# A post-LN layer with inputs packed on the host and a new opening and first turn

### What does this kernel compute?

```python
def attn(x):                                   # x: (16, 256, 256)
    q = x @ Wq                                 # D = 64
    gate = softmax(x @ Wg)                     # 3 gates
    for i in range(3):
        k, v = x @ Wk[i], x @ Wv[i]
        w = sigmoid(decay_logits[i]) ** maximum(diff - 1, 0) * (diff > 0)
        blended += gate[..., i:i + 1] * ((q @ k.T) * w @ v)
    return blended @ Wo * out_scale

def ffn(x):
    h = silu(x @ w_gate) * (x @ w_up)          # 1024 wide
    return sparsify_2to4(h) @ w_down

x = layernorm(x + attn(x))
x = layernorm(x + ffn(x))
```

### What does the change do?

- The host packs the weights in the order in which SBUF holds them, and passes x a second time with tokens and width swapped (`x_t`). The kernel loads `x_t` into `xT_in`, and xT_high and xT_low read it there. TensorE no longer transposes x.
- The loads are spread over the queues of SyncE and ScalarE. Two of the copies that stack q and k of chunk 0 are issued from ScalarE.
- In the opening TensorE runs products on a tile of zeros (`keep_awake`), the first heads' blend moves from GpSimd to VectorE, and so does the low part of w_down. v of chunk 1 is computed ahead of turn 0.
- Turn 0 has its own order: each head of chunk 1 stands between two gate and up products; blend and projection of chunk 1 come after all eight of them. w_down is split within turn 0.
- The mask is read backwards by VectorE in place of being reversed by ScalarE.
- The hardware loop is replaced by turns written out one by one, and the scratch for dynamic DMA is set to 1024.

```diff
+    xt_v = x_t.rearrange("(c b) (k p) t -> c p k b t", b=CB, p=P)
...
+        xT_in = [sb(f"xT_in{k}", [P, KT, TOK], F32) for k in range(2)]
...
-            def xT(n, banks_used=True):
-                pe.wait_ge(x_loaded[n.par], n.half * 16 + 16)
...
-                for k in range(KT):
-                    turn_tiles(xin[n.par], k, xT_done)
...
+            def first_turn():
+                first_gate_up(0, False)
+                pe.wait_ge(v_ready, 2 * PAIRS)
+                scores(1, 0)
+                gate_up(0, 0, 1, False)
+                for m in (2, 3):
+                    retrieve(1, m - 2)
+                    scores(1, m - 1)
+                    gate_up(0, 0, m)
+                pe.wait_ge(wlo, 3 + 8)
+                for m in range(GRP):
+                    retrieve(1, m + 2)
+                    if m + 3 < HEADS:
+                        scores(1, m + 3)
+                    gate_up(0, 1, m)
+                down(0, 0, 0, False)
+                turn_blend(1)
+                down(0, 0, 1, False)
+                project(1)
+                qk(2)
+                down(0, 0, 2, False)
+                for k in range(KT):
+                    x1T(1, k)
+                down(0, 0, 3, False)
...
+            def keep_awake(count):
+                for _ in range(count):
+                    pe.matmul(ps_u[0][:], still[:, 0:P], still[:], start=True, stop=True)
+
+            pe.wait_ge(still_set, 1)
+            keep_awake(10)
+            pe.wait_ge(wlo, 1)
+            qk(0, False)
+            pe.wait_ge(wlo, 2)
+            v(0, ps_y)
+            keep_awake(4)
+            scores(0, 0, ps_g[0], 2)
+            keep_awake(1)
+            scores(0, 1, ps_g[1], 2)
+            pe.wait_ge(qk_lo, 2)
+            for u in range(HEADS):
+                keep_awake(1)
+                retrieve(0, u, ps_a[1 - u // NK], False)
+                if u + 2 < HEADS:
+                    scores(0, u + 2, ps_g[u % 2], 2)
+            qk(1, False, ps_u)
             pe.wait_ge(ident_step, 2)
-            xT(first_chunk, False)
...
+            turn_blend(0)
...
+            project(0, ps_y)
+            v(1, ps_g)
             for k in range(KT):
-                x1T(first_chunk, k)
...
+            first_turn()
+            for c in range(1, CHUNKS - 3):
+                turn(c)
```

More of the change, by code:

```diff
@@ L31, with seq_postln_kernel @@
 PAIRS = NT // 2
[L34 to L65, removed]
+def seq_postln_kernel(nc, x, x_t, w_qk, w_vg, w_o, w_gu, w_down, columns, out):
     x_v = x.rearrange("(c b) (n p) v -> c p (b n) v", b=CB, p=P)
     out_v = out.rearrange("(c b) (n p) v -> c p (b n) v", b=CB, p=P)
+    xt_v = x_t.rearrange("(c b) (k p) t -> c p k b t", b=CB, p=P)
     POW = NG * P
@@ L154, in seq_postln_kernel @@
         sum2, nmean2, ssq2, rstd2, shift2 = (sb(f"{n}2", [P, NT], F32) for n in ("sum", "nmean", "ssq", "rstd", "shift"))
+        still = sb("still", [P, 512], BF16)
         ps_g = [psum(f"ps_g{k}") for k in range(2)]
@@ L192, in seq_postln_kernel, with load_gate_up @@
         y_stored = [sem(f"y_stored{k}") for k in range(2)]
+        def load_gate_up(eng, g):
+            for w in range(2):
+                eng.dma_start(wgu_raw[:, g, w].rearrange("p k i -> p (k i)"), w_gu[g][:, w]).then_inc(wgu_in[g], 16)
         block = ctx.enter_context(nc.Block())
@@ L217, in store_y @@
             def store_y(c):
[L218 to L232, removed]
+                sp.wait_ge(y_ready, c * NT + NT)
+                sp.dma_start(out_v[c], x1[c % 2][:]).then_inc(y_stored[c % 2], 16)
+            sp.dma_start(cols[:], columns).then_inc(small_in, 16)
+            load_xT(0)
             sp.wait_ge(const_set, 1)
             sp.dma_start(powers_dram[:, 0:P], zeros[:]).then_inc(powers_out, 16)
+            load_xT(1)
             sp.wait_ge(dpow_ready, 1)
@@ L246, in _ @@
-            sp.dma_start(wd_raw, w_down.rearrange("(g p j) v -> p g j v", g=NG, j=GRP)).then_inc(wd_in, 16)
-            stack(number(1))
-            def turn(c):
[L250 to L254, removed]
+            for part, width in ((slice(0, P), P), (slice(P, SC), T)):
+                sp.dma_start(wmask[:, :, part],
+                             bass.AP(tensor=powers_dram.tensor, offset=powers_dram.offset,
+                                     ap=[[1, P], [POW + P, NK], [1, width]])).then_inc(mask_in, 16)
@@ new lines, in _ @@
+            sp.wait_ge(qk_lo, 1)
+            stack_q(0)
+            sp.wait_ge(qk_lo, 2)
+            stack_k12(0)
+            load_x(0)
+            load_gate_up(sp, 1)
+            load_x(1)
+            sp.dma_start(wd_raw[0], w_down[0]).then_inc(wd_in[0], 16)
+            sp.wait_ge(xT_lo, 2 * KT)
+            sp.dma_start(wd_raw[1], w_down[1]).then_inc(wd_in[1], 16)
+            load_xT(2)
+            stack(1)
+            def turn(c):
+                n = c + 1
+                load_xT(n + 2)
+                store_y(c - 1)
+                stack(n + 1)
+                sp.wait_ge(x1_ready, n * NT + NT)
+                load_x(n + 2)
@@ L256, in _ @@
+            sp.wait_ge(wd_lo, NG)
+            load_xT(3)
             sp.wait_ge(x1_ready, NT)
-            load_x(number(2))
-            stack(number(2))
+            load_x(2)
+            stack(2)
             sp.wait_ge(x1_ready, 2 * NT)
[L260 to L263, removed]
+            load_x(3)
+            for c in range(1, CHUNKS - 3):
+                turn(c)
+            store_y(CHUNKS - 4)
@@ L374, in turn @@
             def turn(c):
-                gate_softmax(following(c))
-                blend(following(c))
-                stats2(preceding(c))
-                norm2(preceding(c))
-                stats1(following(c))
-                norm1(following(c))
-            gate_softmax(number(0))
-            blend(number(0))
-            pool.wait_ge(wd_hi, 1)
-            pool.tensor_tensor(wd_l[:], wd_raw, wd_h[:].bitcast(F32), ALU.subtract).then_inc(wd_lo, 1)
-            stats1(number(0))
-            norm1(number(0), False)
-            gate_softmax(number(1))
-            blend(number(1))
-            stats1(number(1))
-            norm1(number(1), False)
-            over_chunks(pool, turn, 1, CHUNKS - 2)
+                gate_softmax(c + 1)
+                blend(c + 1)
+                stats2(c - 1)
+                norm2(c - 1)
+                stats1(c + 1)
+                norm1(c + 1)
+            gate_softmax(0)
+            stats1(0)
+            norm1(0, False)
+            gate_softmax(1)
+            blend(1)
+            stats1(1)
+            norm1(1, False)
+            for c in range(1, CHUNKS - 1):
+                turn(c)
             for k in range(2):
-                hs_low(number(CHUNKS - 2), 1, k)
-            stats2(number(CHUNKS - 2))
+                hs_low(CHUNKS - 2, 1, k)
+            stats2(CHUNKS - 2)
             halves = (slice(0, NT // 2), slice(NT // 2, NT))
@@ L523, in turn, with gate_up_high, down_high @@
                 if turn_more:
-                    qk_high(following(n), 0)
-                norm1(n, not first)
+                    qk_high(n + 1, 0)
+                norm1(n)
                 if turn_more:
-                    qk_high(following(n), 1)
+                    qk_high(n + 1, 1)
                 x1T_high(n)
+            def gate_up_high(g):
+                act.wait_ge(wgu_in[g], 32)
+                for w in range(2):
+                    for k in range(KT):
+                        high(wgu_h[:, g, w, k], wgu_raw[:, g, w, k], whi)
+            def down_high(g):
+                act.wait_ge(wd_in[g], 16)
+                high(wd_h[:, g].rearrange("p j v -> p (j v)"), wd_raw[g], wd_hi)
+            def first_turn():
+                for m in range(GRP):
+                    silu(0, 0, m)
+                    magnitude(0, 0, m, False)
+                for m in range(GRP):
+                    silu(0, 1, m)
+                    if m < NG:
+                        down_high(m)
+                hs_high(0, 0, 0)
+                hs_high(0, 0, 1)
+                for m in range(GRP):
+                    magnitude(0, 1, m)
+                bl_high(1)
+                blT_copy(1)
+                xT_high(2)
+                squares1(1)
+                qk_high(2, 0)
+                qk_high(2, 1)
+                norm1(1, False)
+                x1T_high(1)
             def last_turn(c):
-                p = preceding(c)
+                p = c - 1
                 silu(c, 0, 0)
@@ L593, in _ @@
-            x1T_high(number(0))
-            turn(number(0), first=True)
-            over_chunks(act, turn, 1, CHUNKS - 4)
-            turn(number(CHUNKS - 3))
-            turn(number(CHUNKS - 2), turn_more=False)
-            last_turn(number(CHUNKS - 1))
+            xT_high(1)
+            gate_up_high(0)
+            bl_high(0)
+            qk_high(1, 0, ps_u)
+            qk_high(1, 1, ps_u)
+            blT_copy(0)
+            gate_up_high(1)
+            squares1(0)
+            v_copy(1, ps_g)
@@ L601, in _ @@
```

(185 more changed lines are left out.)

435 lines of the change are left out of this document (213 added, 222 removed).

### What does the profiler show before the change?

One profiled execution on the slowest core, in us unless ns is written; L12 is line 12 of the kernel. 1 busy time (PEld: TensorE's weight loads), 2 busy tenths in 40 slices (PEclk: granted clock), 3 DMA queues, 4 the chain that ended last, 5 costly groups with the idle time before them and its releaser, 6 DMA issues.

```text
span 457.3 us, 7056 instructions
## 1 busy us (share of the span) xinstructions
PE 416.4 (91%) x2528; PEld 370.7 (81%) x2528; DVE 326.2 (71%) x552; ACT 202.1 (44%) x408; POOL 143.6 (31%) x207
## 2 busy tenths in 40 slices
PE   3692798899999999999999999999999999899970
PEld 3592587788898989898998989898989898788970
DVE  2358415678779795979687867878697958787980
ACT  3454531173507551564337350755166423644334
POOL 2305204012327213450426132622254053713005
PEclk9855689699999999999999999999999999999986
DMA  4950320006000430015001600142002300100002
GB/s 98 244 228 0 80 81 2 0 2 154 9 1 3 121 85 2 1 57 151 0 0 46 161 0 0 38 108 62 1 0 77 85 2 2 46 1 0 1 0 92
DMA packets 17934, 23.34 MB, mean 51 GB/s; under 512 B 4339, under 2 KB 13046, under 8 KB 17910
## 3 DMA queue, kind: packets, MB, share of 16 engines
q1 hardware_dynamic: 17910, 23.02, 18.4%
HBM read 8.33 MB, written 4.20 MB: 27 GB/s over the span
## 4 chain that ended last, share of the span: by engine, by line
PE 77%; DVE 9%; POOL 4%; ACT 3%; issue 2%; DMA 2%; SPq 2%; POOLq 0%; DVEq 0%; ACTq 0%
PE ps_g L872 6%; PE ps_g L873 6%; PE ps_g L874 6%; PE ps_u L872 6%; PE ps_u L873 6%; PE ps_u L874 6%; PE ps_y L1000 5%; PE ps_y L1002 5%; PE ps_y L1001 5%; PE ps_a L920 4%; PE ps_a L878 3%; PE ps_a L872 3%; PE ps_a L873 3%; PE ps_a L874 3%; PE ps_a L938 3%; PE ps_a L937 3%
## 5 line engine op out<-in xcount | busy, mean ns | idle before, releaser
L447 ACT ACTIVATE sil_all<-ps_g 128x512 f32<-128x512 f32 x64 | 38.0, 593 | 122.4 <-PE ps_g L874 122.4
L661 DVE TENSOR_TENSOR h_all<-sil_all,ps_u 128x512 f32<-128x512 f32 x64 | 43.8, 684 | 34.3 <-PE ps_u L874 29.5
L1000 PE MATMUL ps_y<-wd_h,hs_h 128*128 128x256 f32 x224 | 64.9, 290 | 0.0
L1002 PE MATMUL ps_y<-wd_h,hs_l 128*128 128x256 f32 x224 | 62.6, 279 | 0.0
L1001 PE MATMUL ps_y<-wd_l,hs_h 128*128 128x256 f32 x224 | 62.5, 279 | 0.0
L872 PE MATMUL ps_g<-x1T_h,wgu_h 128*128 128x512 f32 x128 | 53.4, 417 | 0.7 <-DVE x1T_l L604 0.7
L453 ACT ACTIVATE habs<-h_all 128x512 f32<-128x512 f32 x64 | 40.1, 626 | 31.2 <-DVE h_all L661 29.0
L873 PE MATMUL ps_g<-x1T_l,wgu_h 128*128 128x512 f32 x128 | 51.5, 402 | 0.0
L874 PE MATMUL ps_g<-x1T_h,wgu_l 128*128 128x512 f32 x128 | 51.4, 402 | 0.0
L872 PE MATMUL ps_u<-x1T_h,wgu_h 128*128 128x512 f32 x128 | 51.3, 400 | 0.0
L873 PE MATMUL ps_u<-x1T_l,wgu_h 128*128 128x512 f32 x128 | 50.8, 397 | 0.0
(11 more groups left out here) (145 smaller groups left out, 1046.3 us busy)
## 6 DMA issues: line engine op xcount, KB each, us to landing
xin<-in_L_attn_x SPq DMA_DIRECT2D x8, 512.0 KB, 3.5
qdup<-qk SPq DMA_DIRECT2D x16, 256.0 KB, 3.9
kst<-k SPq DMA_DIRECT2D x32, 128.0 KB, 2.7
out_y<-x SPq DMA_DIRECT2D x7, 512.0 KB, 3.0
kst<-qk SPq DMA_DIRECT2D x16, 128.0 KB, 3.8
h_all<-in_L_ffn_w_gate SPq DMA_DIRECT2D x1, 1024.0 KB, 6.1
h_all<-in_L_ffn_w_up SPq DMA_DIRECT2D x1, 1024.0 KB, 8.0
habs<-in_L_ffn_w_down SPq DMA_DIRECT2D x1, 1024.0 KB, 10.0
```

The source lines that it names most:

```text
L447: act.activation(sil[m % 2], ps_g[m % 2][:], ACT.Silu).then_inc(sil_ready, 1)
L661: dve.tensor_tensor(h[g][:, m], sil[m % 2], ps_u[m % 2][:], ALU.mult).then_inc(h_ready, 1)
L1000: pe.matmul(dst, hs_h[g][:, m, cols], wd_h[:, g, j], start=opens, stop=False, skip_group_check=True)
L1002: mm = pe.matmul(dst, hs_l[g][:, m, cols], wd_h[:, g, j], start=False, stop=closes, skip_group_check=True)
```

### What were the times without the change?

| | before |
|---|---|
| time, median of 3 runs | 457.03 us (456.07 to 459.28) |
| profiled execution, its own time | 459.11 us |
| span of the profiled execution | 457.3 us |
| TensorE matmul busy | 416.4 us (91%), 2528 instructions |
| VectorE busy | 326.2 us (71%) |
| ScalarE busy | 202.1 us (44%) |
| GpSimd busy | 143.6 us (31%) |
| chain that ended last | PE 77%, DVE 9%, POOL 4%, ACT 3%, issue 2%, DMA 2%, SPq 2% |
| HBM read, written | 8.33 MB, 4.20 MB |

### What was expected?

After the opening, TensorE was taken to bound the kernel, busy in every stretch of the steady turns. Gains of 5 (transposes), 10 (opening) and 4 us (turn 0) sum to 19 us: 438 us, 8 in 10 between 427 and 450.

### What happened to the run time?

Slower: a run takes 0.6% more time than it did.

The changed kernel took 460.52 us (median of 17 runs, 459.32 to 463.46), the kernel before 457.82 us in the runs beside it (17 runs, 456.07 to 460.25). The ratio is 1.006, with a 95% interval of 1.0041 to 1.008: about 2.7 us slower, where 19 us less were forecast.

A forecast was written before the change was run, and what follows sets the result against it.

The forecast's parts named there:

- the transposes of x that leave TensorE: Six turns: four transposes cost 0.6 us, 0.9 us a turn; removing them saves 5.4 us, entered as 5 us.
- the opening: Before turn 0: earlier first product, two copy queues, faster subtraction and warmed heads save 12 us, of which 10 us is taken.
- turn 0: Turn 0: v in idle time 2.6 us, heads between gate products about 6 us, new wait about 5 us; net 4 us.
- a way to end at 458 us: End of turn 0: wait grows to 20 us, warming products only delay heads; within 1% 0.05, slower by over 1% 0.03.
- the end of turn 0: End of turn 0: late project 1 leaves only qk and one down product beside chunk 1's norm; new wait about 5 us.
- The opening, start of the heads: Opening: first product begins 2 us sooner without transposes; two queues for the stacking copies save 3 us.
- The opening, the heads: Heads of the opening, full at 0.50: save 3 of 12 us if warming products lift the clock part of the time.
- The opening, the tail: Opening's chain: one 4.25 us subtraction for blhl is 0.4 us elsewhere, saving 4 us.

### Why was the prediction wrong?

The prediction said 438 us, from three gains: 5 us for the transposes of x that leave TensorE, 10 us for the opening, and 4 us for turn 0. The kernel took 460.52 us, 1.006 of the kernel before. The order of turn 0 is the main cause: with it alone put back the kernel took 0.9895 of the kernel before. The prediction had named a way to end at 458 us, with a long wait at the end of turn 0 at the lower clock while the warming products only delay the heads. That is how it came, with 9 us of waits and not 20 us, but it was given a small chance and the sum was built on the other side.

**The main cause: the end of turn 0.** The step said that heads between gate products save 6 us, v ahead of the turn 2.6 us, and that the late projection costs a new wait of about 5 us, net 4 us gained. Turn 0 got 4.7 us longer (52.9 to 57.6 us). The first half was right: the stretch of heads at half clock is gone. The price was too low by 9 us. Not only does the projection of chunk 1 come late. The down products of group 0 need its selected hidden values, and VectorE comes to the end of the selection, the multiply of the last gate product, one split of w_down and the low part of the hidden values only 37.3 us into the turn, when TensorE has had nothing left for 5.5 us. The sum had no wait ahead of the down products at all.

TensorE waited 5.5 us there and 3.5 us ahead of q and k of chunk 2. Behind each wait the granted clock was 0.50, the level of 1.2 GHz: 24 down products (starts 0.213 us apart, 0.117 us at the upper level) and four transposes took 6.0 us and would take about 3.2 us, and the 12 products of q and k took 5.3 us and would take 2.8 us (0.427 and 0.233 us apart). That is 9.0 us of waits and 5.3 us of slow clock, 14 us, against the 5 us forecast.

With the order of turn 0 alone put back, on TensorE, VectorE and ScalarE, the kernel took 455.02 us (0.9895 of the kernel before beside it, 7.6 us less than changed) and turn 0 took 51.6 us. The wait ahead of the down products was gone and the one ahead of q and k was 0.2 us. VectorE had the low part of the hidden values no sooner (37.9 us into the turn), but TensorE had gate products until then.

The Trainium skill (TensorE: Matmul & The Clock Gate, Part 1, Wait — 56ns, not 53.3ns?) gives 426.7 ns between the starts of back-to-back 512-column matmuls at the lower clock and 215.7 ns at the upper. The trace agrees at the lower level (0.427 us) and has 0.233 us at the upper, for fp32r products.

**The opening, start of the heads.** The step said that the first product starts 2 us sooner and two queues for the stacking copies save 3 us. The first product did start 1 us sooner in the profile (7.77 against 8.81 us), but in three other kernels with the same opening up to there it started at 9.76 to 10.58 us, so that gain isn't shown. The second head began 0.6 us later (23.65 against 23.02 us). The write of the decay powers took 7.4 us to land and held up the copies of q behind it, and the last copies took 5.3 us from issue to landing, where such copies took 3.8 us before. With the first weight load alone issued late, the copies of q were issued 3 us sooner, but the second head began no sooner (24.63 us, 461.67 us in all). With all bulk loads behind the copies the last of them landed in 3.2 us, and turn 0 began 3.3 us sooner; this is read from one trace. The error was to count issue slots and not the loads in flight.

The Trainium skill (DMA: Bandwidth & Descriptors, Issuing engines are not separate DMA queues) says that DMAs from the scalar, sync and gpsimd engines run on the same 16 DMA engines and interleave. The trace agrees: copies issued 3 us sooner, with loads of another queue in flight, didn't bring the second head forward. No run takes the second issuing engine away alone, so what it bought by itself is not shown.

**The opening, the heads.** The step said that warming products lift the clock part of the time and save 3 of 12 us. The clock stayed at 0.50 from the second head on, and single products of 0.43 us made the stretch 14.3 us and not 12.2 us. Without them it was 2.0 us shorter to the same place, at the same 0.50, and the kernel took 458.99 us (0.9997 of the kernel before, 2.9 us less than changed). TensorE was busy all the time in that stretch before the change too, so there was no idle time for them to fill, and that could be read from the busy time before.

**The opening, the tail.** The step said that the 4.25 us subtraction for the blend's low part would take 0.4 us, 4 us less. It took 0.43 us once GpSimd's split of w_down was gone from beside it:

```profile
38.18 4.50 POOL L385 TENSOR_TENSOR wd_l<-habs,wd_h 128x2048 fp32r<-128x2048 f32 x1
```

The way from the heads' end to turn 0 got 4.2 us shorter. That was the only part of the opening that paid. The move of the blend from GpSimd to VectorE is in the same stretch (two sums of 1.18 and 1.07 us became two of 0.29 us), and no run separates the two.

**The transposes.** The step said 0.9 us a turn, 5.4 us in all. They did leave TensorE, but a turn got only 0.2 us shorter, and the turns behind turn 0 together 0.9 us. TensorE now reaches q and k 0.8 us sooner and waits for the low part of x, which stands behind GpSimd's norm 2 and mean and ScalarE's squares. With x rounded ahead of the squares (nothing else) a turn took 48.6 us where it was 49.0 us, and the later turns together 2.2 us less than changed (457.89 us in all, 0.9968 of the kernel before). The sum took the price of work on the busiest engine as the gain, without asking what ends next at that place: in the kernel before, the low part of x was ready at 249.8 us in turn 3 and TensorE took it at 250.4 us. The slack was 0.6 us where 0.9 us was taken away, and after the wait there the x1 transposes wait once more, 0.3 us for the low part of k.

With all four losses undone together, the kernel took 447.98 us, 2.65% less than before (0.9677 to 0.9793) and 14.9 us less than changed. In its trace the opening was 6.1 us shorter than before where 10 us were forecast, turn 0 was 1.3 us shorter where 4 us were, and the rest 3.1 us where 5 us were. So rather more than half of the forecast gain was there to be had, but in turn 0 hardly any of it, and only in the old order. Two things were removed by none of the runs: the heads of chunk 0 at half clock, and the wait of 5.4 us for norm 1 ahead of turn 0. How much these are worth was not tried.

### What carries over to other kernels?

When a dense engine gets its work reordered, ask what stands beside the slowest chain of the other engines at the end of the stage, not only at the place that the reorder mends: here a stretch of 8 us at half clock was cured, two waits of 9 us in all were opened, and each brought its own stretch at half clock behind it. A product taken off the busiest engine is worth no more than the slack of the operand that it waits for next. Moving work so that it fills idle time of the dense engine gains nothing if the next operand comes from another engine whose list is no shorter. Loads that the critical path doesn't need yet should not be in flight when a small copy on it has to land; here that cost 3.3 us.

### What was not expected of the hardware?

- TensorE ran at 0.50 through the heads of chunk 0, from the second head on, while it was busy 12.2 of 12.2 us in the kernel before and 12.0 of 12.0 us in the changed one without its warming products; with them it was busy 14.0 of 14.3 us, also at 0.50. (With the bulk loads behind the copies it was 0.65 for the first 1.8 us, then 0.50.) In the changed kernel it was back at 1.00 in the middle of the 512-column products that followed.
- With waits of the same length the clock came back at different times from execution to execution. Turn 0 was 57.6 us in one profile and 54.7 us in another with the same instructions up to there: the same waits (5.55 and 3.50 us against 5.54 and 3.50 us), but the upper clock about 5.6 us and about 3 us into the turn, and sooner again within the down products. Differences of 3 us that hang on it need many runs.
- The first product of q and k started between 7.77 and 10.58 us in four kernels whose opening was the same up to there; it waited for the low part of x. The second head began within 23.65 to 24.90 us in all four.
